# Recurrent kernel on one core: state kept per head, products in halves and quadrants, new call orders

### Which function is being tuned?

```python
xn = layernorm(x)
# time mixing: six mixed inputs from xn and its shift, then
r, v, g, w, k, a = ...                     # dense and low-rank products, k normalised per head
for t:                                     # per batch and head, S is 64 x 64
    sa = S @ (-k_t)
    S  = S * exp(w_t) + outer(sa, k_t * a_t) + outer(v_t, kk_t)
    y_t = S @ r_t
s = (groupnorm(y) * gamma + beta + bonus(r, k, v)) * g @ oW.T
# feed forward with experts
for e in range(8):
    out += gate_e * (relu(xn @ wi.T + bi + (xn @ lora_A_e.T) @ lora_B_e.T) @ wo.T + bo)
return x + s * silu(out)
```

### What does the change do?

State and decayed state are held per head (128 x 64 for each batch and head pair) instead of as block-diagonal 128 x 128, and the products with the state are made on 64 x 64 quadrants. The two gram banks now hold `rec_p`'s sums in columns 0 to 255 and the output sums `y` in columns 256 to 511, one bank for each head of a pair; `rec_sa` and `rec_inc` write the bank that the inverse uses. A dense product called with `half=True` is two matmuls, each with 64 of the 128 columns of its stationary operand. The products of `wk_B` are made as 64 x 64 quadrants. Two pairs of small VectorE operations become one each, the state sum becomes one operation, and the orders of calls on all engines are new.

```diff
 
-        state = sb("state", [128, B, 2, 2 * N])
-        dec = sb("dec", [128, B, 2, 2 * N])
+        state = sb("state", [128, B, 2, N])
+        dec = sb("dec", [128, B, 2, N])
 
         yy = sb("yy", [128, G, H, N])
...
+            def mm2(half, out, lhsT, rhs, **kw):
+                for o in ((0, 64) if half else ()):
+                    last = mm(out[o:o + 64, :], lhsT[:, o:o + 64], rhs, **kw)
+                return last if half else mm(out, lhsT, rhs, **kw)
+
...
-                        mm(ZB[p % 2][:, j * 256:(j + 1) * 256], w["wi"][:, c, f:f + 128], xnc[steps["rec"] % 2][:, c, :],
+                        mm2(half, ZB[p % 2][:, j * 256:(j + 1) * 256], w["wi"][:, c, f:f + 128], xnc[steps["rec"] % 2][:, c, :],
                            start=(j == 0 and c == 0), stop=False, skip_group_check=True)
...
             def wk_B():
                 pe.wait_ge(*till("hwk_done", 1))
                 for c in range(2):
-                    mm(used_by("wk_B")[:, c * 256:(c + 1) * 256], w["wk_B"][0:64, c * 128:(c + 1) * 128], h_wk[0:64, :],
-                       start=True, stop=True)
-                    last = mm(used_by("kW")[:, c * 256:(c + 1) * 256], w["wk_B"][64:128, c * 128:(c + 1) * 128], h_wk[64:128, :],
-                              start=False, stop=True, skip_group_check=True)
+                    for o in (0, 64):
+                        mm(used_by("wk_B")[o:o + 64, c * 256:(c + 1) * 256], w["wk_B"][0:64, c * 128 + o:c * 128 + o + 64],
+                           h_wk[0:64, :], start=True, stop=True)
+                        last = mm(used_by("kW")[o:o + 64, c * 256:(c + 1) * 256], w["wk_B"][64:128, c * 128 + o:c * 128 + o + 64],
+                                  h_wk[64:128, :], start=False, stop=True, skip_group_check=True)
                 last.then_inc(S("wk_B_mm"), 1)
...
-                    pe.wait_ge(*till("state_done", 2 * G))
+                    pe.wait_ge(*till("state_done", G))
+                    pe.wait_ge(*till("y_done", 1))
...
-                        pe.wait_ge(*till("y_done", 0))
+                        pe.wait_ge(*till("state_done", 0))
...
-            def from_state(dst, a, g):
+            def from_state(a, g):
                 for c in range(2):
                     for b in range(B):
-                        k = 1 - b
-                        o = 64 * (b if a == 0 else k)
-                        mm(dst[o:o + 64, c * 128:(c + 1) * 128], ar[:, a, g, c, k * STEPS:(k + 1) * STEPS], state[:, k, c, :],
-                           start=(c == 0), stop=False, skip_group_check=True)
+                        for p in range(2):
+                            k, r = 1 - b, 64 * p
+                            o, col = 64 * (b if a == 0 else k), 256 * a + (g * 2 + c) * N
+                            last = mm(GB[p][o:o + 64, col:col + N], ar[r:r + 64, a, g, c, k * STEPS:(k + 1) * STEPS],
+                                      state[r:r + 64, k, c, :], start=(a == 0 and g == 0 and c == 0), stop=False,
+                                      skip_group_check=True)
+                return last
 
             def rec_p(g):
                 pe.wait_ge(*till("ar_scaled", LEVELS))
                 pe.wait_ge(*till("g_stored", LEVELS))
                 if g:
-                    pe.wait_ge(*till("state_done", 2 * g))
-                from_state(GB[g], 0, g)
-                for h in range(H):
-                    for b in range(B):
-                        o, k = 64 * b, 64 * (1 - b)
-                        last = mm(GB[g][o:o + 64, h * N:(h + 1) * N], gm[k:k + 64, h % 2, g, h // 2, b, 0, :],
-                                  z[k:k + 64, g, b, h * N:(h + 1) * N], start=False, stop=True, skip_group_check=True)
+                    pe.wait_ge(*till("state_done", g))
+                from_state(0, g).then_inc(S("ps_mm"), 1)
+                for same in range(2):
+                    if not same:
+                        pass
+                    else:
+                        pe.wait_ge(*till("ps_mm", g + 1))
+                    for c in range(2):
+                        for p in range(2):
+                            b = p if same else 1 - p
+                            h, o, k, col = 2 * c + p, 64 * b, 64 * (1 - b), (g * 2 + c) * N
+                            last = mm(GB[p][o:o + 64, col:col + N], gm[k:k + 64, p, g, c, b, 0, :],
+                                      z[k:k + 64, g, b, h * N:(h + 1) * N], start=False, stop=True, skip_group_check=True)
                 last.then_inc(S("p_mm"), 1)
 
             def rec_sa(g):
...
                 for h in range(H):
                     for b in range(B):
                         o = 64 * b
-                        last = mm(GB[g][o:o + 64, 256 + h * N:256 + (h + 1) * N], tinvT[o:o + 64, h % 2, g, h // 2, :],
+                        last = mm(CB[o:o + 64, h * N:(h + 1) * N], tinvT[o:o + 64, h % 2, g, h // 2, :],
                                   pp[o:o + 64, g, h * N:(h + 1) * N], start=True, stop=True)
                 last.then_inc(S("sa_mm"), 1)
 
...
                 pe.wait_ge(*till("bkt_done", g + 1))
                 for k in range(B):
                     for h in range(H):
-                        o, col = 64 * (h % 2), (2 * k + h // 2) * N
-                        last = mm(GB[g][o:o + 64, col:col + N], bkt[:, g, k, h // 2, o:o + 64],
+                        o, col = 64 * (h % 2), 256 + (2 * k + h // 2) * N
+                        last = mm(CB[o:o + 64, col:col + N], bkt[:, g, k, h // 2, o:o + 64],
                                   z[:, g, 1 - k, h * N:(h + 1) * N], start=True, stop=True)
                 last.then_inc(S("inc_mm"), 1)
 
             def y_state(g):
-                if g:
-                    pe.wait_ge(*till("state_done", 2))
-                else:
-                    pe.wait_ge(*till("last_done", 2))
-                from_state(CB[:, g * 256:(g + 1) * 256], 1, g)
+                pe.wait_ge(*till("p_done", g + 1))
+                from_state(1, g).then_inc(S("ys_mm"), 1)
 
             def rec_y(g):
                 pe.wait_ge(*till("sa_done", 2 * g + 2))
+                pe.wait_ge(*till("ys_mm", g + 1))
                 for h in range(H):
                     for b in range(B):
-                        o, col = 64 * (1 - b), g * 256 + h * N
-                        last = mm(CB[o:o + 64, col:col + N], gm[:, h % 2, g, h // 2, b, 1, :],
+                        o, col = 64 * (1 - b), 256 + (g * 2 + h // 2) * N
+                        last = mm(GB[h % 2][o:o + 64, col:col + N], gm[:, h % 2, g, h // 2, b, 1, :],
                                   z[:, g, b, h * N:(h + 1) * N], start=False, stop=True, skip_group_check=True)
                 last.then_inc(S("y_mm"), 1)
...
                 act.wait_ge(*till("p_mm", g + 1))
-                A(pp[:, g, :], GB[g][:, 0:256], ACT.Copy).then_inc(S("p_done"), 1)
+                A(pp[:, g, :].rearrange("p (c q n) -> p q c n", q=2, n=N),
+                  grams[:, :, g * 128:(g + 1) * 128].rearrange("p q (c n) -> p q c n", n=N), ACT.Copy).then_inc(S("p_done"), 1)
...
-                    A(z_out[o:o + 64, g, b, :], GB[g][o:o + 64, 256:512], ACT.Copy).then_inc(S("sa_done"), 1)
+                    A(z_out[o:o + 64, g, b, :], CB[o:o + 64, 0:256], ACT.Copy).then_inc(S("sa_done"), 1)
 
             def y_out():
                 act.wait_ge(*till("y_mm", G))
-                A(yy[:, :, :, :], CB[:, :], ACT.Copy).then_inc(S("y_done"), 1)
+                A(yy[:, :, :, :].rearrange("p g (c q) n -> p q (g c) n", q=2),
+                  grams[:, :, 256:512].rearrange("p q (x n) -> p q x n", n=N), ACT.Copy).then_inc(S("y_done"), 1)
...
-                for g in range(G):
-                    run(v.tensor_scalar(oh1[:, g, :], hit[:, g, :], hmx[:, g:g + 1], None, ALU.is_equal), "oh1_done")
+                run(v.tensor_tensor(oh1[:, :, :], hit[:, :, :], hmx[:, :].unsqueeze(2).to_broadcast([128, G, E]), ALU.is_equal), "oh1_done")
...
                 dve.wait_ge(*till("inc_mm", g + 1))
                 dve.wait_ge(*till("dec_done", g + 1))
-                for o in (0, 64):
-                    run(v.tensor_tensor(state[o:o + 64, :, :, o:o + 64], dec[o:o + 64, :, :, o:o + 64],
-                                        GB[g][o:o + 64, 0:256].rearrange("p (k c n) -> p k c n", k=B, c=2), ALU.add),
-                        "state_done")
+                run(v.tensor_tensor(state[:, :, :, :], dec[:, :, :, :],
+                                    CB[:, 256:512].rearrange("p (k c n) -> p k c n", k=B, c=2), ALU.add), "state_done")
...
```

More of the change, by code:

```diff
@@ L298, in o_ @@
                     for c in range(2):
-                        last = mm(used_by("o")[:, g * C:(g + 1) * C], zt[:, c, g, :], w["oW"][:, c, :],
+                        last = mm2(half, used_by("o")[:, g * C:(g + 1) * C], zt[:, c, g, :], w["oW"][:, c, :],
                                   start=(c == 0), stop=(c == 1))
@@ L310, in route, with mix @@
                     for c in range(2):
```

(220 more changed lines are left out.)

366 lines of the change are left out of this document (148 added, 218 removed).

### What does the profiler show before the change?

One profiled execution on the slowest core, in us unless ns is written; L12 is line 12 of the kernel. 1 busy time (PEld: TensorE's weight loads), 2 busy tenths in 40 slices (PEclk: granted clock), 3 DMA queues, 4 the chain that ended last, 5 costly groups with the idle time before them and its releaser, 6 DMA issues.

```text
span 1080.4 us, 42666 instructions
## 1 busy us (share of the span) xinstructions
PE 1029.7 (95%) x18530; PEld 824.9 (76%) x18530; DVE 879.1 (81%) x1738; ACT 633.8 (59%) x1435; POOL 455.9 (42%) x541
## 2 busy tenths in 40 slices
PE   5799999999999999999999999999999999999996
PEld 3577778778787877878787787877878787787774
DVE  3488888888888898888888888888888888888854
ACT  2558556474764647566474765647466564755653
POOL 3253353625345263442716335353443626334421
PEclk8799999999999999999999999999999999999997
DMA  7000000000000000000000000000000000000000
GB/s 236 1 13 3 2 3 21 3 22 2 3 22 3 21 3 22 2 4 22 3 22 3 3 22 3 21 3 22 2 3 22 3 21 3 14 10 4 12 4 20
DMA packets 9256, 16.95 MB, mean 16 GB/s; under 512 B 1904, under 2 KB 3824, under 8 KB 8816
## 3 DMA queue, kind: packets, MB, share of 16 engines
q1 hardware_dynamic: 9072, 14.23, 4.1%
HBM read 10.03 MB, written 4.19 MB: 13 GB/s over the span
## 4 chain that ended last, share of the span: by engine, by line
PE 89%; DVE 6%; issue 2%; ACT 2%; SPq 0%; DMA 0%; POOLq 0%; POOL 0%; DVEq 0%
PE bank L256 11%; PE bank L280 10%; PE bank L262 10%; PE grams L450 8%; PE bank L329 5%; PE bank L383 3%; PE bank L376 3%; PE bank L319 3%; PE bank L299 2%; PE bank L476 2%; PE bank L391 2%; PE grams L541 2%; PE grams L530 2%; PE bank L509 2%; PE bank L465 2%
## 5 line engine op out<-in xcount | busy, mean ns | idle before, releaser
L1178 POOL TENSOR_TENSOR bk<-bk,tot 128x256 f32<-128x256 f32 x192 | 146.8, 778 | 145.5 <-PE grams L450 145.5
L1491 DVE COPY_PREDICATED gm<-c_mask_g,grams 128x1024 f32<-128x1024 int32 x96 | 160.1, 1668 | 2.2 <-PE grams L450 2.1
L968 ACT ACTIVATE gl<-gm 32x128 f32<-32x128 f32 x320 | 99.1, 310 | 102.4 <-DVE gm L1491 96.6
L1159 POOL TENSOR_TENSOR xd<-mtmp,xnc 128x512 f32<-128x512 f32 x96 | 133.6, 1399 | 45.5 <-DVE mtmp L1357 45.5
L866 ACT ACTIVATE relu<-bank,prm 128x256 f32<-128x256 f32 x256 | 107.1, 472 | 56.8 <-PE bank L262 55.6
L262 PE MATMUL bank<-xmt,w_lora_B 128*128 128x256 f32 x512 | 138.2, 392 | 0.1
L256 PE MATMUL bank<-xnc,w_wi 128*128 128x256 f32 x512 | 124.7, 386 | 1.9 <-ACT scratch L1145 1.9
L280 PE MATMUL bank<-w_wo,hid 128*128 128x256 f32 x512 | 121.4, 385 | 0.0
L1501 DVE TENSOR_TENSOR ar<-ar,tot 128x512 f32<-128x512 f32 x96 | 90.8, 946 | 30.9 <-PE grams L450 30.9
L450 PE MATMUL grams<-ar,bk 64*64 64x64 f32 x6144 | 111.8, 221 | 2.7 <-DVE ar L1501 1.5
L450 PEld LDWEIGHTS grams<-ar,bk 64*64 64x64 f32 x6144 | 98.7, 134 | 17.8 <-issue 9.9
(11 more groups left out here) (182 smaller groups left out, 2160.8 us busy)
## 6 DMA issues: line engine op xcount, KB each, us to landing
x_in<-x SPq DMA_DIRECT2D x16, 256.0 KB, 2.8
out<-out_t SPq DMA_DIRECT2D x16, 256.0 KB, 2.0
w_wi<-w_wi_dram SPq DMA_DIRECT2D x1, 1024.0 KB, 7.3
w_wo<-w_wo_dram SPq DMA_DIRECT2D x1, 1024.0 KB, 9.4
w_lora_B<-w_lora_B_dram SPq DMA_DIRECT2D x1, 512.0 KB, 9.2
w_x_A<-w_x_A_dram SPq DMA_DIRECT2D x1, 256.0 KB, 2.7
w_x_B<-w_x_B_dram SPq DMA_DIRECT2D x1, 256.0 KB, 2.8
w_kW<-w_kW_dram SPq DMA_DIRECT2D x1, 256.0 KB, 3.2
```

The source lines that it names most:

```text
L968: A(gl[l % 2][o:o + 32, :, :, :].rearrange("p q g (c n m) -> p (q g c) n m", c=2, m=m), right(gm[o:o + 32, :, :, :, b, 0, 32 * k:32 * k + ...
L1159: tt(xd[:, q, :, :], mtmp[:, k % 2, :, :], xnc[steps["front"] % 2][:, :, :], ALU.add).then_inc(S(f"xd_{k}_done"), 1)
L1178: tt(v, v, d, ALU.mult).then_inc(S(f"bk{k}_scaled"), 1)
L1491: run(v.copy_predicated(dst, msk.to_broadcast([128, 32, HALF // m, m]), src), "g_stored")
```

### How fast was the old version?

| what | value |
|---|---|
| median time | 1080.48 us |
| the profiled execution's own time | 1082.31 us |
| its span | 1080.4 us |
| TensorE matmuls (PE), busy share of the span | 95% (1029.7 us, 18530 instructions) |
| VectorE (DVE) | 81% (879.1 us) |
| ScalarE (ACT) | 59% (633.8 us) |
| GpSimd (POOL) | 42% (455.9 us) |
| share of PE in the chain that ended last | 89%; DVE 6%, issue 2%, ACT 2% |

### Did it help?

The kernel now needs 3.8% less time.

The changed kernel takes 1039.2 us (median of four runs, 1037.22 to 1043.12) against 1080.18 us before (now four runs): the ratio is 0.9623, 95% interval 0.9593 to 0.9654.

The account below looks back on a forecast made before the run. TensorE was taken to bound the kernel; savings of 1.2, 0.5 and 0.4 us less 0.2 us of new waits give 1.9 us a step, times fifteen 28 us, hence 1052 us, range 1028 to 1077 us.

Parts of the forecast that it names:

- TensorE bounds the kernel.: Full step: TensorE busy 58.65 of 59.82 us, idle 1.17 us, VectorE working 50.64 us; TensorE time is what counts.
- Changes of tile shape fall from 46 to 39 a step, worth 1.2 us: TensorE, by the listed orders: about 46 changes a step before, 39 after, each costing 0.15 to 0.2 us.
- the halves themselves cost nothing: Dense products on TensorE: two halves run side by side, so splitting a product should add no time.
- The state products: 0.5 us a step.: TensorE: four calls of 0.44 to 0.59 us before; sixteen 64 x 64 instructions take about 0.3 us; saves 0.5 us.
- The idle time: 0.4 us a step gained: TensorE's 1.17 us idle: fewer VectorE operations and a long product before the last inverse link save 0.4 us.
- new waits 0.2 us lost: TensorE waiting for its own state products and for group norm at the step's end costs 0.2 us a step.
- the sum of 1.9 us a step: Net gain per step from shape changes, state products and idle time, less new waits; times fifteen, 28 us.
- VectorE delivers late and TensorE waits 3 us more a step: Strongest way to a slower kernel: hidden units, inverse links or group norm late; 1097 us; chance of slower 0.11.

### Why was the prediction right, and where its terms were off?

**Main cause.** Halves and per-head state, put into the new orders, take TensorE's busy time from 1040.0 to 997.8 us, 42.2 us, on an engine that has almost nothing to wait for; the kernel became 41.0 us faster. Against the kernel before, the profiles show 31.9 us less TensorE work (1029.7 to 997.8 us) and 11.1 us less of other time, 43.0 us in these two executions. The new orders by themselves, with whole products and the block-diagonal state of before (the new banks and the quadrants of `wk_B` stay), took 1080.2 us, ratio 0.9996 (0.9984 to 1.0007): they cut the time without TensorE work from 50.7 to 41.2 us, and add 10.3 us of TensorE work. They have four more changes of tile shape a step, 50 against 46; at 0.15 us each and fifteen steps that is 9 us, an estimate. With the halves alone undone the kernel took 1056.65 us, with the state products alone in their old form 1053.95 us. No run puts the halves and the per-head state into the orders of before, so what they bring without the new orders is not shown.

**"TensorE bounds the kernel."** Right. In every variant, what changed the time was TensorE's busy time or its idle time, and full steps of the variants have hardly any idle time left.

**Changes of tile shape fall from 46 to 39 a step, worth 1.2 us, and the halves themselves cost nothing.** Right in mechanism and size: counted in the traces, a step has 46 before and 39 after. These seven are what is left of two movements: the new orders alone raise the count to 50, and halves and state together take it down to 39. Eight half instructions behind a product of their own shape took 0.86 us, as four whole ones do, and with whole products in their place the step was 1.08 to 1.22 us longer for seven changes, 0.15 to 0.17 us each. The Trainium skill, in "TensorEngine Tiling (Array Packing)", section "Key Properties", says that a change of tiling mode drains the engine and that tiles work independently of each other; the trace shows a price for the one, 0.15 to 0.17 us, and agrees with the other, with 0.86 us for the eight halves.

**The state products: 0.5 us a step.** Mis-sized. Added up along the chain of one step, the state products, `rec_p` and `rec_sa` took 4.50 us before and 3.61 us after, 0.89 us less. The 0.5 us does not follow from the forecast's own rows: the four calls took 0.59, 0.59, 0.44 and 0.44 us, and four calls of sixteen instructions at 1.10 / 60 us take 1.17 us together, which leaves 0.89 us; that the measured sum is the same is chance, for in the trace it is made up otherwise: the two calls ahead of `rec_p` take 0.39 us each, the two others run partly alongside `rec_sa`, and `rec_p`'s second part falls from 0.61 to 0.54 us. Part of that is changes of shape, which the term of 46 to 39 holds already. Over sixteen steps 0.89 us is 14 us, and 14.8 us were lost when the old form was put back alone.

**The idle time: 0.4 us a step gained, new waits 0.2 us lost.** Both mis-sized, and these made most of the error: TensorE's work fell by 1.78 us a step where the two terms above gave 1.7, but the idle time, with 0.2 us net in the forecast, fell from 1.17 to 0.04 us, 1.13 us gained. New waits did not appear in the step; in three of the last thirteen full steps TensorE stood idle for 0.3 to 1.1 us. The whole idle time of a step hung on one VectorE call, the first expert's search, that stood before the inverse's last link: moving that call alone in the kernel before gave 1065.89 us. The forecast named fewer VectorE operations and a long product ahead of that link as the cause; the new order also makes this call earlier, ahead of the inverse's first link instead of its last, and the run with that one call moved (there to a later place) shows that its place alone decides the wait. So the sum of 1.9 us a step was 2.91 us in the traces, and 1052 us became 1039.2.

**What the sum hid.** It added the parts as if each would keep its value without the others. The orders are worth nothing without halves and quadrants, although the idle time that they end is worth 15.1 us in the old order. With the halves undone 17.5 us are lost, with the state undone 14.8 us, with both 41.0 us, about 9 us more than the two together. Two more changes of shape a step explain part of it: a step has 50 changes with both undone, 46 with the halves undone, 41 with the state undone and 39 in the kernel after, so the state spares four beside whole products and two beside halves. At 0.15 us and about fifteen steps that is some 5 us, an estimate from these counts; TensorE's busy times in the four runs (1040.0, 1019.3, 1014.4 and 997.8 us) leave 4.1 us. Whether there is more is not shown. The medians are uncertain by one to three us each, and with the state products as sixteen instructions of 64 columns the same reckoning leaves 2.3 us (21.4 us lost for the state, 41.1 for both). The run with both undone also shows waits of 0.5 to 1.3 us in single steps that the trace puts down to no engine, in an execution that took 2.9 us more than its median.

**"VectorE delivers late and TensorE waits 3 us more a step", 1097 us.** It did not happen: the step after shows 0.04 us of idle time.

### What carries over to other kernels?

When TensorE is busy for 98% of a step, count changes of tile shape along the chain: each cost 0.15 to 0.17 us here, and a dense product made as two halves beside column-halved work took the same time as a whole one without that cost. Decide the order and the shapes together, since an order that ends the idle time may pay it back in changes of shape, as this one did until the shapes were fitted to it. And before the idle time is mended by a new order, look at which single call ends it: moving that one call gave 15.1 us here.

### What did the runs show of the hardware that was not expected?

Products of the same tile shape overlap across calls. In the kernel after, `rec_sa` (L557) and then `y_state` (L526) are issued, sixteen instructions each. The timeline of TensorE, 525.4 to 526.5 us (start, us, engine, line, operation):

```profile
...
525.50 0.51 PE L557 MATMUL bank<-pp,tinvT 64*64 64x64 f32 x10
525.80 0.27 PE L526 MATMUL grams<-state,ar 64*64 64x64 f32 x1
525.85 0.28 PE L557 MATMUL bank<-pp,tinvT 64*64 64x64 f32 x3
...
525.96 0.23 PE L526 MATMUL grams<-state,ar 64*64 64x64 f32 x1
525.97 0.22 PE L557 MATMUL bank<-pp,tinvT 64*64 64x64 f32 x1
...
```

`y_state` starts while `rec_sa`, which keeps two of the four quadrants busy, is still starting its own; the starts are as the profiler recorded them, the ends are modelled. Together they held the chain for 0.87 us (525.55 to 526.42), where `rec_sa` alone takes 0.63 us beside whole products. The Trainium skill, in "TensorE: Matmul & The Clock Gate", section "The mechanism", says that matmuls start and end strictly in program order; these starts (525.80 us before 525.97 us) do not agree with that.
